# Residual sums moved from VectorE into TensorE's accumulation, output copies moved to ScalarE, and decays placed ahead of evictions

### What does this kernel compute?

```python
h = concat([tok(x), txt(x_txt)], axis=1)                 # (64, 324, 192)
xn = layernorm(h)
# mixing: _L0_attn_ref(xn)
xp, z = split(xn @ W_in); xp = silu(xp)
x_dbl = xp @ W_x
dt = softplus(x_dbl[..., :48] @ W_dt + b_dt)
Bm, Cm = x_dbl[..., 48:64], x_dbl[..., 64:]
# per token: s = exp(dt * A) * s + (dt * xp) * Bm ;  ys = sum over states of s * Cm
y = (ys + D_skip * xp) * silu(z)
m = xn + y @ W_out                                       # first residual (of the mixing)
h = h + layernorm(m) * gamma + beta
# feed-forward: _L0_ffn_ref(layernorm(h))
h = h + (gelu(layernorm(h) @ W0.T + b0) @ W1.T + b1)     # last residual
```

### What does the change do?

- The residuals of the mixing are added for tiles 0 and 1 by TensorE, as a matmul of the identity with `x_post` that opens the accumulation in the bank. No sum is written for these two tiles: VectorE's statistics and ScalarE's normalisation read the bank itself. Tile 2 is still summed by VectorE, now ahead of the wait for tiles 0 and 1. The bank is given back when ScalarE has normalised, instead of when VectorE has summed.
- The last residual (all three tiles) is added by TensorE in the same way. ScalarE copies the finished output from the banks to `obuf` in unit 15 of the same step, instead of VectorE summing it in unit 0 of the next.
- In units 4, 9, 10, 11 and 12 ScalarE writes the decays before the evictions of that unit, instead of after them.

```diff
@@ -239,7 +239,6 @@
         prod_done = sem("prod_done")
         fold_done = sem("fold_done")
         o_filled = sem("o_filled")
-        o_drained = sem("o_drained")
         g_filled = sem("g_filled")
         g_drained = sem("g_drained")
         h2b_done = sem("h2b_done")
@@ -636,11 +635,11 @@
                     last = nc.scalar.activation(states[:, buf, t], dt_rep[:, chunk, t], ACT.Exp, scale=A[:, e, q:q + 1])
                 last.then_inc(dA_done, 1)
 
-            def normalise(b, which, x, out, done):
+            def normalise(b, which, tiles, out, done):
                 act.wait_ge(rstd_done[which], b.count(1, 1))
                 act.wait_ge(shift_done[which], b.count(1, 1))
                 for t in range(3):
-                    nc.scalar.activation(out[:, t, :], x[:, t, :], ACT.Identity, bias=shift[:, which, t:t + 1],
+                    nc.scalar.activation(out[:, t, :], tiles[t], ACT.Identity, bias=shift[:, which, t:t + 1],
                                          scale=rstd[:, which, t:t + 1]).then_inc(done, 1)
 
             def step(s):
@@ -677,8 +676,13 @@
                     nc.scalar.activation(relu[:, k, :], bank[:, 0:NTOK], ACT.Relu, bias=b_dt[:, k:k + 1])\
                         .then_inc(drains(s, f"D{k}"), 1)
 
+
+                late = (4, 9, 10, 11, 12)
+
                 for j in range(UNITS):
 
+                    if j in late:
+                        decay_of(j + DECAYS)
                     if j == 1 and s.ahead:
                         bank = wait_filled(act, s, "X0")
                         nc.scalar.activation(dt_rows, bank[DT0:DT0 + R, 0:NTOK], ACT.Copy).then_inc(rows_done, 1)
@@ -709,10 +713,12 @@
                     if j == 13 and s.front:
                         gates(f, "M", 0, (2,))
 
-                    decay_of(j + DECAYS)
+                    if j not in late:
+                        decay_of(j + DECAYS)
 
                     if j == 3 and s.behind:
-                        normalise(c, 1, res, xn2, mixed_done)
+                        both = free_bank(s.batch)
+                        normalise(c, 1, [both[:, 0:C], both[:, C:2 * C], res[:, 2, :]], xn2, mixed_done)
                     if j == 4 and s.ahead:
                         act.wait_ge(abs_done, a.count(3, 3))
                         nc.scalar.activation(th[:, 0:KD], th[:, 0:KD], ACT.Exp, scale=-1.0).then_inc(sp_act, 1)
@@ -729,9 +735,9 @@
                         nc.scalar.preload_act_table_set("exp_and_others")
                     if j == 8 and s.front:
                         wait(act, x_posted, s.batch.count(1, 1))
-                        normalise(f, 0, h[:, f.par], xn[:, f.par], xn_done)
+                        normalise(f, 0, [h[:, f.par, t, :] for t in range(3)], xn[:, f.par], xn_done)
                     if j == 7 and s.behind:
-                        normalise(c, 2, res, xn2, xn2_done)
+                        normalise(c, 2, [res[:, t, :] for t in range(3)], xn2, xn2_done)
                     if j == 11 and s.behind:
                         nc.scalar.preload_act_table_set("gelu_apprx_tanh_and_others")
                         wait_drained(act, s, "F4")
@@ -748,6 +754,13 @@
                             nc.scalar.activation(xz[:, a.par, KD:2 * KD], xz[:, a.par, KD:2 * KD], ACT.Silu)\
                                 .then_inc(gate_done, 1)
                         nc.scalar.preload_act_table_set("exp_and_others")
+                    if j == 15 and s.behind:
+                        act.wait_ge(out_stored[c.par], c.pair_count(32) + 1)
+                        act.wait_ge(g_filled, c.count(1, 1))
+                        nc.scalar.activation(obuf[:, c.par, 0:2, :].rearrange("p t c -> p (t c)"), free_bank(s.batch),
+                                             ACT.Copy).then_inc(g_drained, 1)
+                        bank = wait_filled(act, s, "G1")
+                        nc.scalar.activation(obuf[:, c.par, 2, :], bank[:, 0:C], ACT.Copy).then_inc(drains(s, "G1"), 1)
 
             run(act, step)
 
@@ -784,7 +797,8 @@
                         if k == 0:
                             wait(pe, g_drained, b.count(1, -1))
                         if k == 1:
-                            wait(pe, o_drained, b.count(1, 0))
+
+                            wait(pe, mixed_done, b.count(3, 0))
                         nc.tensor.matmul(y, d_diag[:, k, :], xz[:, b.par, k, :], start=True, stop=False)
                     last = nc.tensor.matmul(y[BLOCK * i:BLOCK * i + BLOCK, :], fold[:],
                                             prod[:, j % PRODS, r * NTOK:(r + 1) * NTOK], start=False,
@@ -822,12 +836,16 @@
                                                        ident[0:n, 0:n])
                         last.then_inc(full, 1)
 
-                def to_tokens(tiles, bank, x, weights, n):
+                def to_tokens(tiles, bank, x, weights, n, rest=None):
+
                     for i, t in enumerate(tiles):
-                        t0 = TOK[t][0]
+                        t0, m = TOK[t]
+                        y = bank[:, i * C:(i + 1) * C]
+                        if rest is not None:
+                            nc.tensor.matmul(y, ident[0:m, :], rest[0:m, t, :], start=True, stop=False)
                         for k in range(n):
-                            last = nc.tensor.matmul(bank[:, i * C:(i + 1) * C], x[:, k, t0:t0 + P], weights[:, k, :],
-                                                    start=(k == 0), stop=(k == n - 1))
+                            last = nc.tensor.matmul(y, x[:, k, t0:t0 + P], weights[:, k, :],
+                                                    start=(rest is None and k == 0), stop=(k == n - 1))
                     return last
 
                 for j in range(UNITS):
@@ -845,7 +863,8 @@
                     if j == 1 and s.behind:
 
                         pe.wait_ge(y_read, c.count(KD, KD))
-                        to_tokens((0, 1), free_bank(s.batch), yz, w_out, KD).then_inc(o_filled, 1)
+                        pe.wait_ge(x_posted, c.count(1, 1))
+                        to_tokens((0, 1), free_bank(s.batch), yz, w_out, KD, x_post).then_inc(o_filled, 1)
                         bank, full = begin(s, "O1")
                         to_tokens((2,), bank, yz, w_out, KD).then_inc(full, 1)
                     if j == 2 and s.ahead:
@@ -892,10 +911,11 @@
                         pe.wait_ge(gelu_done, c.count(1, 1))
                         if s.scan:
                             pe.wait_ge(y_read, s.batch.count(KD, 2))
-                        to_tokens((0, 1), free_bank(s.batch), gT, w1, KH).then_inc(g_filled, 1)
+                        pe.wait_ge(h2b_done, c.count(1, 1))
+                        to_tokens((0, 1), free_bank(s.batch), gT, w1, KH, res).then_inc(g_filled, 1)
                     if j == 14 and s.behind:
                         bank, full = begin(s, "G1")
-                        to_tokens((2,), bank, gT, w1, KH).then_inc(full, 1)
+                        to_tokens((2,), bank, gT, w1, KH, res).then_inc(full, 1)
 
             run(pe, step)
 
@@ -987,11 +1007,11 @@
             for q in range(2):
                 nc.vector.memset(obuf[0:1, q, 2, 0:1], 0.0).then_inc(out_stored[q], 1)
 
-            def moments(b, which, x, last=None):
+            def moments(b, which, tiles, last=None):
                 for t in range(3):
                     if t == 2 and last is not None:
                         dve.wait_ge(*last)
-                    nc.vector.bn_stats(stats[:, which, t, :], x[:, t, :]).then_inc(stat_done[which], 1)
+                    nc.vector.bn_stats(stats[:, which, t, :], tiles[t]).then_inc(stat_done[which], 1)
                 wait_alone(dve, stat_done[which], b.count(3, 3))
                 for t in range(3):
                     nc.vector.bn_aggr(mv[:, which, t, :], stats[:, which, t, :]).then_inc(mv_done[which], 1)
@@ -1023,7 +1043,7 @@
                     .then_inc(y_read, 1)
 
             def step(s):
-                f, c, e = s.batch.plus(2), s.batch.plus(-1), s.batch.plus(-2)
+                f, c = s.batch.plus(2), s.batch.plus(-1)
 
                 def embed():
                     wait(dve, h_posted, s.batch.count(1, 1))
@@ -1031,36 +1051,26 @@
                     nc.vector.tensor_tensor(h[:, f.par, 0:2, :], bank[:, 0:2 * C].rearrange("p (t c) -> p t c", c=C),
                                             pos[:], ALU.add).then_inc(drains(s, "P0"), 1)
                     wait_drained(dve, s, "P0")
-                    moments(f, 0, h[:, f.par], (txt_copied, f.count(1, 1)))
-
-                def sum_tokens(t0, t1, bank, x, out):
-                    return nc.vector.tensor_tensor(out[:, t0:t1, :],
-                                                   bank[:, 0:(t1 - t0) * C].rearrange("p (t c) -> p t c", c=C),
-                                                   x[:, t0:t1, :], ALU.add)
+                    moments(f, 0, [h[:, f.par, t, :] for t in range(3)], (txt_copied, f.count(1, 1)))
 
                 def mixed():
+
```

(28 more changed lines are left out.)

### What does the profiler show before the change?

The page is one execution under the profiler, slowest core; times in us unless marked ns, Lnnn a source line. Parts: engine busy times, 40 slices in busy tenths (PEclk is TensorE's granted clock), DMA queues, the critical chain, the costliest instruction groups (busy, mean ns, idle before and its releaser), DMA issues.

```text
span 4309.3 us, 67837 instructions
## 1 busy us (share of the span) xinstructions
PE 3703.7 (86%) x18213; PEld 2259.4 (52%) x18213; DVE 3839.4 (89%) x3768; ACT 3336.9 (77%) x6023; POOL 3742.7 (87%) x2786
## 2 busy tenths in 40 slices
PE   2688988888888889889889888888899889888886
PEld 2345555555555555555555555555555555555554
DVE  6699999999999999989989999999989989989985
ACT  1588788788787887887887788887888887887874
POOL 3698898898898899889898899899899888899884
PEclk9699899999999998988988999989988988989987
DMA  2323323323323333333323333332332332333330
GB/s 56 132 94 119 126 95 113 128 96 110 128 98 108 128 102 104 128 102 104 128 99 107 128 100 106 128 103 103 128 110 96 128 108 98 128 102 104 122 104 11
DMA packets 187985, 464.60 MB, mean 108 GB/s; under 512 B 23701, under 2 KB 97236, under 8 KB 187952
## 3 DMA queue, kind: packets, MB, share of 16 engines
q1 hardware_dynamic: 182352, 463.54, 31.9%
q0 software_dynamic: 5600, 0.67, 0.1%
HBM read 388.14 MB, written 82.18 MB: 109 GB/s over the span
## 4 chain that ended last, share of the span: by engine, by line
PE 26%; DVE 22%; issue 19%; POOL 15%; ACT 12%; DMA 5%; DVEq 1%; POOLq 0%; ACTq 0%; SPq 0%
DVE states L1004 14%; PE work L807 13%; POOL big L539 8%; PE y_ps L789 6%; ACT states L636 5%; DMA big<-u_blocks 3%; PE work L865 2%; DVE big L1014 2%; DMA u_blocks<-u 2%; DVE stats L994 2%; POOL corr L590 1%; ACT L740 1%; POOL rstd L524 1%; PE y_ps L788 1%; PE y_ps L829 1%
## 5 line engine op out<-in xcount | busy, mean ns | idle before, releaser
L539 POOL TENSOR_TENSOR big<-big,bcr 128x972 f32<-128x972 f32 x1024 | 2296.1, 2259 | 269.9 <-DMA big<-u_blocks 203.7
L1004 DVE TENSOR_TENSOR_SCAN states<-states,big 128x972 f32<-128x972 f32 x1024 | 2235.2, 2183 | 270.0 <-ACT states L636 146.7
L636 ACT ACTIVATE states<-big,A 128x324 f32<-128x324 f32 x3072 | 1464.0, 524 | 228.3 <-DVE big L1014 217.1
L1014 DVE TENSOR_TENSOR big<-states,bcr 128x972 f32<-128x972 f32 x1024 | 1192.7, 1165 | 80.4
L789 PE MATMUL y_ps<-big,fold 128*32 128x324 f32 x6144 | 915.2, 472 | 213.4 <-DVE big L1014 212.3
L807 PE MATMUL work<-xT,w_in 96*128 96x324 f32 x1536 | 641.3, 567 | 155.3 <-ACT xz L652 153.4
L807 PEld LDWEIGHTS work<-xT,w_in 96*128 96x128 f32 x1536 | 342.1, 237 | 439.7 <-issue 192.7
L789 PEld LDWEIGHTS y_ps<-big,fold 128*32 128x32 f32 x6144 | 182.4, 110 | 669.8 <-DVE big L1014 357.6
L807 PE MATMUL work<-x2T,w 96*128 96x324 f32 x1536 | 471.9, 451 | 13.2 <-ACT gT L658 12.1
L807 PEld LDWEIGHTS work<-x2T,w 96*128 96x128 f32 x1536 | 277.6, 190 | 211.3 <-issue 83.3
L829 PEld LDWEIGHTS y_ps<-w,gT 128*128 128x128 f32 x1536 | 354.7, 252 | 25.9 <-issue 12.3
(11 more groups left out here) (131 smaller groups left out, 4625.1 us busy)
## 6 DMA issues: line engine op xcount, KB each, us to landing
big<-dt_blocks SPq DMA_DIRECT2D x256, 486.0 KB, 8.3
big<-u_blocks SPq DMA_DIRECT2D x256, 486.0 KB, 7.0
bcr<-bc_rows SPq DMA_DIRECT2D x128, 648.0 KB, 5.0
img<-img_dram SPq DMA_DIRECT2D x64, 588.0 KB, 3.7
u_blocks<-u SPq DMA_DIRECT2D x192, 162.0 KB
dt_blocks<-dt SPq DMA_DIRECT2D x192, 161.5 KB
out_dram<-obuf SPq DMA_DIRECT2D x64, 147.0 KB
out_dram<-obuf SPq DMA_DIRECT2D x64, 96.0 KB
```

Source lines behind the costliest of these rows:

```text
L539: nc.gpsimd.tensor_tensor(rows3(dBx[:, r, :]), rows3(u_rep[:, chunk, :]), bcr[:, b.par, 0, q, None, :].broadcast_to([P, ROWS, NTOK]), ALU. ...
L636: last = nc.scalar.activation(states[:, buf, t], dt_rep[:, chunk, t], ACT.Exp, scale=A[:, e, q:q + 1])
L1004: nc.vector.tensor_tensor_scan(states[:, buf, 0:UNIT], states[:, buf, 0:UNIT], dBx[:, j % DRIVES, :], 0.0, ALU.mult, ALU.add).then_inc(sca ...
L1014: nc.vector.tensor_tensor(rows3(prod[:, r, :]), rows3(states[:, buf, 0:UNIT]), bcr[:, b.par, 1, q, None, :].broadcast_to([P, ROWS, NTOK]), ...
```

### How long did it take before?

| | before |
|---|---|
| median of 3 executions | 4306.86 us (4303.36 to 4318.04) |
| the profiled execution's own time / its span | 4311.07 us / 4309.3 us |
| VectorE (DVE) busy | 3839.4 us, 89% |
| GpSimd (POOL) busy | 3742.7 us, 87% |
| TensorE (PE) matmul busy | 3703.7 us, 86% |
| ScalarE (ACT) busy | 3336.9 us, 77% |
| DMA queue of the loads and stores | 31.9% of 16 engines |
| mean granted TensorE clock | 0.899 |
| chain that ended last | PE 26%, DVE 22%, issue 19%, POOL 15%, ACT 12%, DMA 5% |

### What was expected?

VectorE was taken to bound the stretch from unit 14's scan to unit 3's weighing, TensorE and ScalarE elsewhere. VectorE's savings, mostly eaten by its new wait, left 0.5 us a step, 32 us over 64 steps: 4275 us, range 4210 to 4345.

### What happened to the run time?

The kernel now needs 0.58% more time.

The changed kernel took 4339.73 us (median of 6 runs, 4333.68 to 4345.01), the kernel before 4312.45 us in its 6 runs (4303.36 to 4320.57). The ratio is 1.0058, 95% interval 1.0041 to 1.0075: 27 us slower. The range of the forecast held the time; its direction was wrong.

The account below looks back on a forecast made before the run.

Parts of the forecast that it names:

- the net of 0.5 us: Whole step: something of VectorE's saving remains after its new wait, a net gain of 0.5 us a step, 32 us over 64.
- the strongest way to the other side: Delayed evictions push TensorE's feed-forward chain and the mixing's bank later: net loss 0.6 us a step, 4345 us; slower 0.28.
- The savings: VectorE loses output and mixing sums, nominally 1.42 us a step; earlier decays take about 0.7 us from each of two waits.
- The residual products: TensorE gets three identity products for the output and two for the mixing, costing 5 x 0.19 = 0.95 us.
- The late start: Unit 12's evictions, now behind a decay, start the feed-forward's second product on TensorE some 0.7 us later.
- The wait: VectorE waits 1 to 2 us for the mixing's bank, its 0.94 us slack used up, eating most of the saving.
- The half-speed hope: TensorE's 1.34 us wait after the time-step logits shrinks, which may return part of the stretch at granted clock 0.50.

### Why was the prediction wrong?

**What was forecast.** 4275 us, a gain of 0.5 us in each of the 64 steps, with a chance of 0.28 for slower. The kernel took 4339.73 us against 4312.45, a loss of about 0.4 us a step.

**The main cause.** With the decay of unit 12 behind the evictions again, and everything else of the change kept, the kernel took 4314.52 us, 1.0000 (0.9989 to 1.0012) of the kernel before. In the changed kernel ScalarE writes a 1.44 us decay there before it evicts the input projections' banks. TensorE stands idle 3.14 us for that eviction (3.11 us before, for an eviction that came 1.3 us sooner). Its third projection and everything in order behind it, which is the feed-forward's second product, the last folding of the sample and the mixing's output projection, start 1.3 us later against the scan of unit 8 than before. VectorE then waits 117.7 us for the last folding, where the kernel before has next to no such wait (0.2 us in all). With the decay back behind the evictions the third projection started 22.06 us behind the scan of unit 8 again (22.10 us before the change, 23.42 us with it), and this wait was 28.4 us. The same new order on the kernel before, without any sum moved, gave 4327.69 us, 1.0035. The repair holds only with the other four decays ahead of their evictions: with all five back the kernel took 4334.58 us, 1.0049 (1.0032 to 1.0065), for a reason given below.

**The step that failed: the net of 0.5 us.** The prediction saw both sides of the account, and took the gain for the larger. It named the strongest way to the other side rightly: late evictions push TensorE's stream, and with it the mixing's bank, by more than VectorE saves. It priced that way at 4345 us. Over the whole execution VectorE had 63.2 us less work, 42.6 us less waiting for decays and 39.9 us less for drives, against 174.2 us of new waits for TensorE: a loss of 28.5 us, 0.44 us a step, where a gain of 0.5 us was forecast. These terms of the sum were off.

- *The savings.* The sums taken off VectorE were put at 1.42 us a step or a little less, and its busy time fell by 0.99 us. Earlier decays were to save 0.7 us at each of two scans. They did in the step shown (2.15 to 1.44 us at unit 14, 0.76 us to none at unit 6), but over the execution the waits for decays shrank by 0.67 us a step.
- *The residual products.* They were priced at 5 x 0.19 = 0.95 us, from a row of six instructions in 1.14 us. Every product is two instructions in these rows, so that row was three products of 0.38 us. In the chain the five took 0.33 + 0.34 + 0.52 + 0.52 + 0.33 = 2.04 us, twice the price. Each row's count has to be held against the code's loop before it is divided.
- *The late start.* It was put at 0.7 us, without working, and was 1.3 us, nearly the whole decay of 1.44 us. The decays put ahead in units 9 to 11 did not bring the gelu (the activation ahead of these evictions) forward. It starts 18.47 us behind the scan of unit 8 in the kernel before (2303.12 to 2321.59) and 18.43 us behind it in the changed one (2317.72 to 2336.15). ScalarE now waits for VectorE's weighing ahead of those decays (0.52 and 1.06 us), where it waited for TensorE's projections before. Nothing offset the delay in unit 12.
- *The wait.* It was forecast as 1 to 2 us, ahead of the mixing. The two waits sum to 174.2 us or 2.7 us a step, and 1.84 us of it stands ahead of the gate of unit 1. That gate needs the last folding of the sample, and the folding stands in TensorE's order behind the whole second product of the feed-forward. In the kernel before it was done 1.3 us ahead of the gate (2336.20 against 2337.49 us). The prediction did not look at this consumer, and counted only the 0.94 us of slack at the mixing.

**What was right.** VectorE's work and its waits for decays fell, and a wait for the mixing's bank came. ScalarE had room for the copies, 0.47 + 0.31 us a step: in the step shown it stood idle 1.17 us behind them, after the next decay, for TensorE.

**The half-speed hope.** The prediction also hoped that TensorE's idle time of 1.34 us behind the time-step logits would shrink, and with it the stretch at half speed behind it. The idle time stayed 1.34 us. The stretch shrank all the same, as these windows show (window, length, busy PE, PEld, DVE, ACT, POOL; granted clock, DMA share, GB/s), first of the kernel before, then of the changed one:

```profile
2348.00:2351.00 3.00, 1.66 (x10) 0.36 (x8) 2.90 (x3) 2.86 (x8) 2.59 (x6) 0.91 0.00 0
2351.00:2354.00 3.00, 3.00 (x9) 1.98 (x7) 2.90 (x3) 2.27 (x6) 3.00 (x3) 0.50 0.00 0
2354.00:2357.00 3.00, 3.00 (x7) 0.88 (x6) 2.65 (x2) 1.30 (x4) 2.86 (x3) 0.50 0.00 0
2357.00:2360.00 3.00, 3.00 (x8) 1.09 (x9) 2.49 (x3) 2.94 (x5) 3.00 (x3) 0.50 0.00 0
2360.00:2365.00 5.00, 5.00 (x31) 4.25 (x30) 4.69 (x9) 4.95 (x7) 4.40 (x3) 0.93 0.00 0
```

```profile
2367.00:2374.00 7.00, 7.00 (x16) 3.23 (x16) 6.79 (x5) 6.60 (x13) 6.35 (x4) 0.53 0.00 0
```

That is some 10 us at half speed before and some 7 us after, and the mean granted clock rose from 0.899 to 0.912. The kernel was slower nevertheless. The Trainium skill, "TensorE: Matmul & The Clock Gate", Part 1, names two states, 1.2 and 2.4 GHz, the lower one for an idle or cold array. The trace of the changed kernel agrees: eight instructions of a projection take 4.69 us at 0.50 and 2.45 us at 1.00.

**Why the parts do not add.** The new order alone costs 0.35%, the moved sums alone (all decays back) 0.49%, both 0.58%, and the moved sums with all but unit 12's order nothing. Taking the residual products out gave back only 12 us, though they were 2.04 x 64 = 131 us of TensorE's chain. The traces show the time moving into other waits: the wait for decays rose from 104.1 to 185.8 us, and a half-speed stretch of 6.5 us appeared behind the scan of unit 8. With all decays back, the late start was repaired to 22.10 us, but the projection ran at half speed, 2.53 us instead of 1.36. The table follows TensorE's stream through one step of each kernel, all between 64.8 and 64.9 us long, in us behind the scan of unit 8:

| kernel | third projection starts | mixing's projection ends |
|---|---|---|
| before | 22.10 | 39.29 |
| changed | 23.42 | 42.20 |
| changed, decay of unit 12 back | 22.06 | 40.85 |
| changed, all five decays back | 22.10 | 42.18 |
| changed, without the residual products | 24.20 | 42.69 |

In the last two rows 6 to 7 us of this stream run at half speed, in the first three 3.4 us. That uses up what the edit gives, and the stream ends at least as late as in the changed kernel.

A theory that the half-speed stretches are the loss itself was tested and fell. Identity products were put as filler into TensorE's two idle places of a step, ahead of the logits of unit 3 and ahead of the third projection of unit 13. In the kernel before, 8 and 20 of them raised its granted clock from 0.899 to 0.962 and cost it 0.23%. Filled by 8 and 20 products, the changed kernel was 6 us faster than the equally filled kernel before. Filled by 4 and 12, it was 25 us slower. It stays open how much of the 27 us is due to each part, and why the changed kernel and two of its variants, without the residual products and with all decays back, settle in steps of 64.85 us (44 of 59 steps in the changed kernel, 20 of 59 in the one before). The new order alone alternates steps of 64.34 and 65.37 us, 64.85 us on average. In each kernel with filled idle places at most one step has that length, but the changed kernel with only unit 12's decay put back, unfilled too, has it in 9 of 63; what makes a kernel settle is not shown. A kernel in which TensorE never falls to half speed was not made.

### What carries over to other kernels?

Before an operation is put ahead of an eviction, ask what that eviction releases. Here 1.44 us on ScalarE held the start of some 18 us of TensorE's in-order stream, and the consumer that waited longest was not the one looked at (the mixing) but one ahead of it in that stream (a gate behind the folding). When four engines are each 77 to 89% busy, work taken off one of them is a gain only up to the next engine's lag: price it by that slack, and count on the remainder coming back as another wait. Undo a change piece by piece too: putting back one of its five moved decays took away the whole loss, and putting back all five took away only 5 us.

### What did the runs show of the hardware that was not expected?

- A change can make some steps shorter and others longer. With 4 and 12 filler products in TensorE's two idle places the changed kernel ran steps of 62.7 us, and 16 of 59 steps over 66 us. In one such long step 2.2 us of idleness was followed by 18 us (2587 to 2605 us) at a granted clock of 0.53.
- Two of the variants and the changed kernel repeat a step of 64.85 us, although their TensorE streams differ by up to 2 us a step. In the variant without residual products 54 of 59 steps have that length, in the one with all decays back 53.
- Reading the bank instead of SBUF cost VectorE's statistics nothing that shows: 0.63 us for two tiles from the bank, 0.34 us for one from SBUF, together 0.89 us as the two rows overlap, against 0.88 us for three from SBUF before. ScalarE's output copies took 0.47 and 0.31 us, VectorE's sums of the same tiles 0.54 and 0.34 us.
